# A decoder layer on one core: a ring of three probability tiles, contexts in pairs, softmax sums over 128 columns, and earlier input loads for the first units

### What is the reference?

```python
x = _layernorm(x + _L0_attn_ref(x, w_qkv, w_out))
x = _layernorm(x + _L0_xattn_ref(x, ctx, ctx, q_w, q_b, k_w, k_b, v_w, v_b, o_w, o_b))
x = _layernorm(x + _L0_ffn_ref(x, router_w, w1, w2, shared_gate_up, shared_down, shared_gate_w))
# both attentions, for each head:
#   softmax(q @ k.T * scale [with mask]) @ v, heads joined, then the output projection
```

### Which lines change?

Probabilities lie in a ring of three tiles instead of two. The context and the sums of tiles 0 and 1 come together after the transposed scores of tile 2, those of tiles 2 and 3 together after the loop. The sums of both halves of a tile are made by one matmul of 128 columns in place of two of 64, and the matmuls that spread the inverse sums have 128 columns in place of 64, four pairs in place of eight. A row of the value blocks has 64 numbers in place of 80. The input of a unit is loaded a slot sooner (unit s+4 in slot s, the second unit's before the first slot) and ScalarE converts it after the third exponential in place of near the slot's end; the first units' input parts lie in other buffers for that. SyncE issues the loads for the transposed scores ahead of those for the scores of A units, and those of A0 a slot later. GpSimd adds the output bias a slot later and splits the input between the keys' and the queries' rotation. Two fills of VectorE move to its beginning.

```diff
-V_PAIR = 80
+V_PAIR = 64
+RING = 3
-        probs = sb("probs", [P, 2, H * S])
+        probs = sb("probs", [P, RING, H * S])
...
@@ in16
-            if (a, n) == ("A", 1):
-                return x1t16[:, 1]
-            if (a, n) == ("B", NG - 1):
+            if a == "A" and n in (1, 2):
+                return x2t16[:, n - 1]
+            if (a, n) == ("B", NG - 2):
                 return xt16[:]
...
@@ SyncE, slot
-                u, v, w, after = unit(s), unit(s + 1), unit(s + 2), unit(s + 3)
-                if after:
-                    load_input(*after)
+                u, v, w, later = unit(s), unit(s + 1), unit(s + 2), unit(s + 4)
+                waits = later and unit(s + 3)[0] == later[0]
+                if later and not waits:
+                    load_input(*later)
...
-                        if n == 0:
-                            sp.wait_ge(zeroed[a], ZERO_FILLS[a])
-                        stack_for_scores(a, n, "q")
-                        if n not in BY_SCALAR:
-                            stack_for_scores(a, n, "k")
...
-                if u and v and u[0] == v[0]:
+                if v and (s == -1 or (u and u[0] == v[0])):
                     stack_for_t(*v, "q")
                     stack_for_t(*v, "k")
+                if w and a == "A":
+                    if n == 0:
+                        sp.wait_ge(zeroed[a], ZERO_FILLS[a])
+                    stack_for_scores(a, n, "q")
+                    if n not in BY_SCALAR:
+                        stack_for_scores(a, n, "k")
...
-                if w and not (v and v[0] == a):
+                if w and s > -2 and not (v and v[0] == a):
                     stack_for_t(a, n, "q")
                     stack_for_t(a, n, "k")
+                if waits:
+                    load_input(*later)
...
+            load_input("A", 1)
             slot(-2)
...
@@ GpSimd, slot
                 if w and w[0] == "B":
                     rope_sum_and_lo(w[1], "k", 1)
+                if after:
+                    input_lo(*after)
+                if before and before[0] == "A":
+                    add_out_bias(before[1])
+                if w and w[0] == "B":
                     rope_sum_and_lo(w[1], "q", 2)
...
-                if after:
-                    input_lo(*after)
...
@@ TensorE, context
-                                           v_block[a][:, PAIRS * t + p, 32 * x:32 * x + 32],
-                                           probs[:, t % 2, p * P + x * S:p * P + x * S + S],
+                                           v_block[a][:, PAIRS * t + p, 24 * x:24 * x + 32],
+                                           probs[:, at_t, p * P + x * S:p * P + x * S + S],
...
-                    for x in range(2):
-                        for c in range(4):
-                            p = 4 * i + c
-                            md = pe.matmul(y_bank[32 * c:32 * c + 32, 0:S], den_ones[:, 4 * t + 2 * i + x, :],
-                                           probs[:, t % 2, p * P + x * S:p * P + x * S + S],
-                                           start=(t == 0 and i == 0 and x == 0),
-                                           stop=(t == TILES - 1 and i == 1 and x == 1), skip_group_check=True)
+                heads = probs[:, at_t, :].rearrange("p (i c x q) -> p c x i q", i=2, x=2, q=S)
+                for x in range(2):
+                    for c in range(4):
+                        md = pe.matmul(y_bank[32 * c:32 * c + 32, 0:2 * S], den_ones[:, 2 * t + x, :],
+                                       heads[:, c, x], start=(t == 0 and x == 0),
+                                       stop=(t == TILES - 1 and x == 1), skip_group_check=True)
...
@@ TensorE, spread_sums
-                for k in range(8):
+                for t in range(TILES):
                     for part in (inv_hi, inv_lo):
-                        mm = pe.matmul(y_bank[:, k * S:(k + 1) * S], spread[:, k, :], part[:],
+                        mm = pe.matmul(y_bank[:, t * P:(t + 1) * P], spread[:, t, :], part[:],
...
@@ TensorE, slot
                         t_scores(*u, t)
-                        if t > 0:
-                            context(*u, t - 1)
+                        if t == 2:
+                            context(*u, 0)
+                            context(*u, 1)
...
                 if u:
-                    context(*u, TILES - 1)
+                    context(*u, 2)
+                    context(*u, 3)
@@ ScalarE, exps
-                if t >= 2:
-                    act.wait_ge(probs_used[a], 4 * n + t - 1)
+                if t >= RING:
+                    act.wait_ge(probs_used[a], 4 * n + t - RING + 1)
...
@@ ScalarE, slot
+                    if t == 2 and after:
+                        input_hi(*after)
...
-                if after:
-                    input_hi(*after)
@@ VectorE, beginning
+            dve.memset(q_rows["A"][96:128], 0.0).then_inc(zeroed["A"], 1)
+            dve.memset(k_rows["A"][96:128], 1.0).then_inc(zeroed["A"], 1)
             dve.wait_ge(w_hi_ready, 1)
...
             slot(-2)
-            dve.memset(q_rows["A"][96:128], 0.0).then_inc(zeroed["A"], 1)
-            dve.memset(k_rows["A"][96:128], 1.0).then_inc(zeroed["A"], 1)
```

More of the change, by code:

```diff
@@ L126, in decoder_layer @@
         masks = sb("masks", [S, 3, S], F16)
-        den_ones = sb("den_ones", [P, 16, 32])
-        spread = sb("spread", [P, 8, P], F16)
+        den_ones = sb("den_ones", [P, 8, 32])
+        spread = sb("spread", [P, TILES, P], F16)
         half_neg = sb("half_neg", [P, TILES])
@@ L148, in decoder_layer @@
         neg_max_t = {a: sb("neg_max_t" + a, [H, G], F16) for a in "AB"}
-        probs = sb("probs", [P, 2, H * S])
+        probs = sb("probs", [P, RING, H * S])
         ctx_raw = sb("ctx_raw", [P, G])
-        inv_den = sb("inv_den", [P, S])
-        inv_hi, inv_lo = sb("inv_hi", [P, S], F16), sb("inv_lo", [P, S], F16)
+        inv_den = sb("inv_den", [P, 2, S])
+        inv_hi, inv_lo = sb("inv_hi", [P, 2, S], F16), sb("inv_lo", [P, 2, S], F16)
         ctx_s = sb("ctx_s", [P, TILES, 2, S])
@@ L406, in norm_rows, with add_out_bias @@
                                    ALU.mult).then_inc(normed[j], 1)
+            def add_out_bias(n):
+                if n == 0:
+                    pool.wait_ge(out_bias_ready, 1)
+                pool.wait_ge(normed["A"], n + 1)
+                if n >= 3:
+                    pool.wait_ge(res_ready["B"], n - 2)
+                pool.tensor_tensor(x1b[:, n % 3], res["A"][:], out_bias.to_broadcast([P, TILES, D]),
+                                   ALU.add).then_inc(biased, 1)
             def slot(s):
                 u, v, w, after = unit(s), unit(s + 1), unit(s + 2), unit(s + 3)
+                before = unit(s - 1)
                 done = normed_at(s)
@@ L420, in slot @@
                     norm_rows(n, "A", res["A"][:], res["A"][:])
[L421 to L427, removed]
                 if u and u[0] == "B":
@@ L580, in context @@
             def context(a, n, t):
+                at_t = (TILES * SLOT[a, n] + t) % RING
                 if t == 0:
@@ L755, in input_hi @@
                 act.wait_ge(in_loaded[a], 16 * n + 16)
-                if (a, n) == ("A", 2):
+                if (a, n) == ("A", 3):
                     act.wait_ge(v_written["A"], 1)
+                elif (a, n) == ("B", NG - 2):
+                    act.wait_ge(v_written["A"], NG)
                 elif (a, n) == ("B", NG - 1):
-                    act.wait_ge(v_written["A"], NG)
-                elif n > 0 and (a, n) != ("A", 1):
+                    act.wait_ge(v_written["B"], NG - 2)
+                elif n > 0 and not (a == "A" and n < 3):
                     act.wait_ge(v_written[a], n)
@@ L813, in exps @@
                 a, n = unit(s)
-                if t >= 2:
-                    act.wait_ge(probs_used[a], 4 * n + t - 1)
+                if t >= RING:
+                    act.wait_ge(probs_used[a], 4 * n + t - RING + 1)
                 elif s > 0:
                     b, m = unit(s - 1)
-                    act.wait_ge(probs_used[b], 4 * m + t + 3)
+                    act.wait_ge(probs_used[b], 4 * m + TILES + t - RING + 1)
                 for half in range(2):
                     act.wait_ge(t_written[a], 8 * n + 2 * t + half + 1)
-                    act.activation(probs[:, t % 2, half * 512:half * 512 + 512], place["t", a, n, t, half][:, :],
-                                   ACT.Exp, scale=SCALE).then_inc(probs_ready[a], 1)
+                    act.activation(probs[:, (TILES * s + t) % RING, half * 512:half * 512 + 512],
+                                   place["t", a, n, t, half][:, :], ACT.Exp, scale=SCALE)\
+                       .then_inc(probs_ready[a], 1)
             def keep_context(s):
@@ L844, in turned_hi @@
                 act.wait_ge(x_turned[a], n + 1)
-                if a == "A" and n == 1:
-                    act.wait_ge(v_written["A"], 2)
+                if a == "B" and n < 2:
```

(16 more changed lines are left out.)

### What did one profiled run look like?

The page is one execution under the profiler, slowest core; times in us unless marked ns, Lnnn a source line. Parts: engine busy times, 40 slices in busy tenths (PEclk is TensorE's granted clock), DMA queues, the critical chain, the costliest instruction groups (busy, mean ns, idle before and its releaser), DMA issues.

```text
span 456.3 us, 18150 instructions
## 1 busy us (share of the span) xinstructions
PE 385.5 (84%) x7780; PEld 287.1 (63%) x7780; DVE 320.6 (70%) x934; ACT 223.9 (49%) x400; POOL 171.7 (38%) x167
## 2 busy tenths in 40 slices
PE   3429696689599999999999999999979998797892
PEld 1106464466477777767776777777667786675671
DVE  2494464366558768876988698868887688398874
ACT  3314255344446466646665666564625556624330
POOL 8429352417401623262236323634535240222122
PEclk9658998799979999999999999999989999999897
DMA  7482728733773177416743583356331812000001
GB/s 225 144 258 75 233 104 202 165 96 101 150 205 105 51 148 184 125 50 139 165 111 105 127 187 84 97 143 108 106 62 40 175 41 59 4 4 0 24 1 46
DMA packets 26591, 50.74 MB, mean 111 GB/s; under 512 B 3984, under 2 KB 17040, under 8 KB 24976
## 3 DMA queue, kind: packets, MB, share of 16 engines
q1 hardware_dynamic: 26160, 48.77, 41.9%
q10 hardware_dynamic: 352, 0.82, 0.6%
HBM read 34.63 MB, written 14.68 MB: 108 GB/s over the span
## 4 chain that ended last, share of the span: by engine, by line
PE 66%; DVE 14%; DMA 5%; issue 5%; ACT 3%; POOL 3%; SPq 2%; ACTq 1%; POOLq 0%; DVEq 0%
PE bank L546 13%; PE bank L654 12%; PE bank L591 7%; PE bank L482 6%; PE bank L622 6%; PE bank L600 6%; PE bank L484 5%; PE bank L483 5%; DMA q_rowsB<-scratch_qB 3%; DVE moe L1093 3%; PE bank L537 2%; DVE stats L1004 2%; DVE neg_maxB L981 1%; PE bank L610 1%; SPq L280 1%
## 5 line engine op out<-in xcount | busy, mean ns | idle before, releaser
L821 ACT ACTIVATE probs<-bank 128x512 f32<-128x512 f32 x128 | 69.5, 596 | 47.3 <-PE bank L546 46.1
L1093 DVE SCALAR_TENSOR_TENSOR moe<-bank,gate,moe 128x128 f32<-128x128 f32 x256 | 72.0, 344 | 14.7 <-PE bank L654 13.7
L654 PEld LDWEIGHTS bank<-w,act_h 128*128 128x128 f32 x576 | 73.2, 194 | 11.3 <-ACT act_h L840 4.6
L654 PE MATMUL bank<-w,act_h 128*128 128x128 f32 x576 | 76.5, 281 | 2.6 <-ACT act_h L840 2.5
L840 ACT ACTIVATE act_h<-bank 128x512 f32<-128x512 f32 x72 | 41.7, 592 | 70.5 <-PE bank L484 70.0
L600 PE MATMUL bank<-probs,den_ones 128*32 128x64 f32 x2048 | 55.9, 222 | 4.5 <-issue 4.3
L981 DVE TENSOR_REDUCE neg_maxA<-bank 128x8 f16<-128x512 f32 x64 | 41.1, 688 | 19.9 <-PE bank L546 19.8
L981 DVE TENSOR_REDUCE neg_maxB<-bank 128x8 f16<-128x512 f32 x64 | 41.2, 689 | 18.4 <-PE bank L546 18.4
L600 PEld LDWEIGHTS bank<-probs,den_ones 128*32 128x32 f32 x2048 | 40.4, 112 | 6.0 <-issue 6.0
L622 PE MATMUL bank<-wo,ctx_s 128*64 128x128 f32 x512 | 33.6, 287 | 3.3 <-DVE ctx_s L997 3.1
L622 PEld LDWEIGHTS bank<-wo,ctx_s 128*64 128x64 f32 x512 | 29.6, 143 | 5.6 <-DVE ctx_s L997 4.2
(11 more groups left out here) (171 smaller groups left out, 764.2 us busy)
## 6 DMA issues: line engine op xcount, KB each, us to landing
q_rowsA<-scratch_qA SPq DMA_DIRECT2D x8, 384.0 KB
q_blockA<-scratch_qA SPq DMA_DIRECT2D x32, 96.0 KB
k_rowsA<-scratch_kA SPq DMA_DIRECT2D x8, 384.0 KB
k_blockB<-scratch_kB SPq DMA_DIRECT2D x16, 192.0 KB
q_rowsB<-scratch_qB SPq DMA_DIRECT2D x8, 384.0 KB
q_blockB<-scratch_qB SPq DMA_DIRECT2D x16, 192.0 KB
k_rowsB<-scratch_kB SPq DMA_DIRECT2D x8, 384.0 KB
k_blockA<-scratch_kA SPq DMA_DIRECT2D x24, 96.0 KB
```

Source lines behind the costliest of these rows:

```text
L654: mm = pe.matmul(to[:, t * P:(t + 1) * P], source[:, t * P:(t + 1) * P], w2[:, e, :], start=True, stop=True)
L821: act.activation(probs[:, t % 2, half * 512:half * 512 + 512], place["t", a, n, t, half][:, :], ACT.Exp, scale=SCALE).then_inc(probs_ready ...
L1093: ins = dve.scalar_tensor_tensor(out=moe[:, n % 2, t, :], in0=place["expert", n, e][:, t * P:(t + 1) * P], scalar=gate[:, n % 2, t, column ...
```

### How fast was the old version?

| | before |
|---|---|
| time, median of 3 runs | 458.83 us (456.36 to 459.27) |
| the profiled execution's own time | 458.93 us |
| its span | 456.3 us |
| TensorE matmul busy | 385.5 us (84%) |
| VectorE busy | 320.6 us (70%) |
| ScalarE busy | 223.9 us (49%) |
| GpSimd busy | 171.7 us (38%) |
| mean granted TensorE clock | 0.938 |
| chain that ended last: TensorE / VectorE / DMA / issue | 66% / 14% / 5% / 5% |

### Faster or slower?

The kernel now needs 3.6% less time.

The kernel takes 442.84 us after the change (median of 4 runs, 438.69 to 443.26) against 458.79 us before: 16.0 us less, a ratio of 0.964 with a 95% interval of 0.959 to 0.970. Run again on another chip it took 442.61 us against 458.04, ratio 0.969 (0.962 to 0.975). On the chip of the experiments that make one part of the change alone, the kernel before spread from 450.40 to 462.06 us in 13 runs, with a median of 455.79, and over those within 1.5% of the fastest it took 453.59, so that gains there are given as a range: the order of the contexts 1.1 to 2.0 us, the sums 5.4 to 7.6, the inputs 2.9 to 5.1.

What follows compares the result with a forecast made beforehand. TensorE was taken to set the pace in steady slots, a chain of transfers and splits at the start. Start 4, sums 2 and order 4 us made 10 us, giving 448.8 us, range 440 to 457.

Steps and rivals of the forecast that it cites:

- the start: Kernel start: TensorE's wait for the third unit's late-split input falls away with that input a slot sooner; 4 us gained.
- the sums: Sums in 128 columns: same columns streamed, half as many matmuls of twice the length, fewer switches, less issue idle; about 2 us.
- the order of the contexts: Contexts in pairs save four tiling changes a slot, 7 us over 16 slots; 3 us taken back for exponentials; net 4 us.
- the prediction's other case: Sums cost by the matmul, not the column: 64 tiles save another 0.23 us each, time near 437 us.
- The strongest rival: Exponentials hold TensorE about 0.6 us at tile 2 every slot, 10 us; ends near 464 us; chance of slower 0.09.
- Its other half: Early slots: the splits moved into the stretch of the exponentials delay the rotated queries by 3 us.
- Two sums at the side: Side totals: near 464 us from 10 and 3 us lost against the savings; near 437 us from 64 tiles at 0.23 us.

### Why was the prediction right, and which of its terms were wrong?

The forecast was faster by 10 us, to 448.8; measured were 16.0 us, to 442.84. It had three terms: the start 4 us, the sums 2 us, the order of the contexts 4 us. Direction and range came true, but the weights of the terms did not: the sums were worth far more than their term, the order its term only together with them, and the start gained by another wait than the one told. That the three together came near is in part luck.

**The main cause is the sums: half as many matmuls over twice the columns.** With the sums over 128 columns alone the kernel took 448.22 us instead of 455.79, 5.4 to 7.6 us less; with them alone put back to 64 columns in the changed kernel it took 454.49 instead of 442.61, 11.9 us more. The prediction gave them 2 us. Its reason on the streaming was right: the same columns pass, 16 sums of 128 take 0.44 us where 16 of 64 took 0.23, and a tile's context and sums take 1.02 us from their start to the next scores against 1.03 before. So the prediction's other case, that sums cost by the matmul and bring about 437 us, is out. What was mis-sized was the idle time of TensorE in which it waits for nothing that the profile shows, and which falls inside rows of like matmuls. From 80 us on it was 6.3 us in 9 stalls before, 1.7 us in 3 with the halved sums alone. And it is not a fixed amount: put the contexts of two tiles together without halving the sums, and the run of short matmuls between two blocks of scores grows from 64 to 128, and the stalls are 13.7 us (order alone) and 15.9 us (order and inputs). With everything changed they are 3.2 and 5.4 us in two traces. So the stalls of the traces account for 4.6 us of what the sums were worth alone, and for 10.5 of the 11.9 when they were put back (15.9 against 5.4 on the same chip). The term should have been read as a price that the new order raises, not as 4.3 us of which some might go.

What the stalls are is inferred. They fall at the same place in the list in several kernels (the last of 16 sums behind a run of short matmuls: 1.12 us before, 1.57 us with the order alone), they shrink when the matmuls are fewer at the same columns, and the profile's instruction queue moved 61 packets and 1.00 MB before, 52 and 0.85 MB after. That fits an engine that has used up its list faster than more of it arrives. No run delayed or hastened that supply by itself. The Trainium skill, "Runtime: NRT & Kernel Launch", section "Instruction fetch mechanics", says that the list is fetched in blocks of 16 KiB; 1.00 MB in 61 packets, 16.4 KB each, agrees. It also says that this is hidden because instructions are dispatched more slowly than the store is filled; stalls of up to 3.0 us here do not agree, if they are what they seem.

**The order of the contexts** was given 4 us, for four fewer changes between tilings a slot. Alone it gained 1.1 to 2.0 us, not clear of noise (ratio 0.995, 0.989 to 1.001); put back in the changed kernel, where the stalls are few, it cost 4.7 us. So the term was about right, and it is seen only together with the halved sums: in a steady slot of a cross-attention unit the stretch from the first transposed scores to the first hidden rows went from 11.72 us (243.55 to 255.27) to 10.84 (234.64 to 245.48). A wait of 0.46 us for VectorE at its end, in the kernel before, is part of that difference; the other 0.42 us are about the 0.44 that the prediction had for the changes between tilings. With the order put back that wait is there again, 0.47 us, so it went with the order too, which the prediction did not have. The Trainium skill, "TensorEngine Tiling (Array Packing)", section "Key Properties", says that a change of tiling mode drains TensorE; the 0.11 us by which the last sums before other scores outlasted the sums in between agrees.

**The start** was given 4 us, for the wait of 7.8 us for the third unit's split input. Loading the inputs sooner alone gained 2.9 to 5.1 us, but not by the way that was told. That wait did fall away, and the first transposed scores start at 31.23 us instead of 36.58. The first unit's output is nevertheless 1.4 us later, because GpSimd, no longer waiting for that input, now runs its fills beside VectorE's mask copies: these take 14.0 us in place of 7.0 (sums of the four), and the second unit's maxima stand behind them. With the fills held back until the copies were done the copies took 7.0 us again and the first unit was 3.0 us sooner than with the change as it is. The gain lies at a wait that the prediction did not have: TensorE stood 3.10 us for the fourth unit's input, until GpSimd had split it. With the inputs alone loaded sooner this wait is gone, and the second unit follows the first after 21.65 us instead of 25.36, the third the second after 22.32 instead of 22.41. In the kernels with the order alone and with the sums alone the wait stayed, 2.58 and 2.91 us, though the second unit followed after 23.57 and 22.91 us there, so part of the 3.7 us is scatter. What the start as a whole is worth in the changed kernel is not settled: the third unit's output came 5.2 us sooner than before in one trace of it and 1.3 us sooner in the other. The landing of the rotated queries between these two units took 10.31 us before and 6.97 and 7.97 after, but 7.46 with the sums alone, where no transfer was moved, so the new order of the transfers is not shown to have hastened it.

**The strongest rival** said that the exponentials would hold TensorE for 0.6 us at the third tile of every slot, to near 464 us. They do not: from 80 us on TensorE's waits for probabilities are 0.7 us in all after the change and 0.5 before. The gaps between the blocks of scores before the contexts are short, 0.59 to 0.76 us from start to start. Its other half, that rotated queries come 3 us late in the early slots, did not happen either: they landed at 80.29 us instead of 84.11. Two sums at the side do not come out of the prediction's own terms: 10 and 3 us against savings of 10 give 461.8 us and not 464, and 64 tiles at 0.23 us are 14.7 us, which from 448.8 gives 434 and not 437. The forecast does not rest on either.

The parts may not simply add. Order and inputs together gained 3.5 us, sums and inputs 10.7, all three 15.4 on the same chip: the sums are worth 11.9 us with the new order and 5.4 to 7.6 alone, the order 4.7 us with the halved sums and 1.1 to 2.0 alone. The times leave it open whether the sums and the order help each other (the intervals of the ratios reach up to 4.9 us for the order alone and 10 us for the sums alone); the stalls of the traces say that they do. The twelve slots behind the third unit say the same, one trace of each kernel but the last: 285.2 us before, 281.9 with the order alone, 279.7 with the sums alone, 281.8 with the inputs alone; 282.3 and 280.5 in the changed kernel with the sums or the order put back; 273.0 and 273.8 in its two traces.

### What carries over to other kernels?

Where an engine runs long rows of short instructions, look at its idle time with no releaser, and see how it falls on the list: fewer and longer instructions can be worth more than the idle time that is seen now (up to 11.9 us here, where 6.3 were seen), and a reordering that puts short ones together may pay little until they are fewer. A wait that the profile calls issue can also be a wait for a semaphore; a look at what ended just before it, and at what the program waits for there, tells the two apart. And a gain by stage that one trace shows is to be looked for in a second trace of the same kernel. When an engine is freed of a wait, ask what it will do in that time and beside whom: GpSimd's fills, released early, doubled the time of VectorE's copies.

### What did the runs show of the hardware that was not expected?

VectorE's copies of 16-bit masks took 1.22 us and 2.28 us alone, and 1.42 to 4.61 us while GpSimd filled other tiles; GpSimd's fills were longer too (the last but one 5.54 us after the change, 3.51 before). The Trainium skill, "SBUF — State Buffer", section "SBUF: two separate sides", tells of a pair of ports that VectorE's fast modes and GpSimd lock for a whole instruction; the trace agrees, since a copy of 1.22 us took 4.61, about its own time and one fill. It goes the other way too: GpSimd's split of the third unit's input took 3.33 us in the kernel before, beside those copies, and the same instruction took 1.15 us in the kernel after, where it ran ahead of them. Read so, most of the 3.33 us that the prediction put down to the split were a wait for a copy; no run held that split apart from them with all else kept.

The kernel before spread widely on one chip, 450.40 to 462.06 us in 13 runs, and little on the other, 455.00 to 460.40 in 13. On the first chip the kernel with the halved sums alone lay within 447.73 to 448.70 in 4 runs, and the one with the inputs alone, whose stalls were as before, within 449.91 to 451.27 in 4. What spreads the times is not shown.
